# Graph network layer: padding the stationaries of the turn and the projection to 128 rows and columns

## What was changed

Three buffers get a wider name. The K and V weights and the turned rows get 64 more partitions, and the picked pieces get 64 more columns; all of these are set to zero once, at the start. The turn's stationary for piece k is now 128 columns: piece k and what lies next to it, which is piece k + 1 or, for the last, the zeros. Its product has 128 rows in PSUM, and ScalarE reads the first 64, which are the same as before. The projection's stationary and moving operand have 128 rows, of which the last 64 are zero.

```diff
--- before.py
+++ after.py
@@ -168,7 +168,8 @@
         eps_col = sb("eps_col", [P, 1])
         eps2_col = sb("eps2_col", [P, 1])
         zeros = sb("zeros", [P, D])
-        wqkv_sb = sb("wqkv_sb", [D, 3 * D])
+        wqkv_wide = sb("wqkv_wide", [P, 3 * D])
+        wqkv_sb = wqkv_wide[0:D, :]
         wo_sb = sb("wo_sb", [D, D])
         ff1w_sb = sb("ff1w_sb", [D, FF])
         ff2w_sb = sb("ff2w_sb", [P, 2, D])
@@ -202,8 +203,9 @@
         x1_space = sb("x1_space", [P, NT, D])
         x1_sb = x1_space[0:NP, :, :]
         x1_flat = x1_space[:, :, :].rearrange("p t d -> p (t d)")
-        turned_sb = x1_flat[0:D, 0:P]
-        picked_sb = x1_flat[:, P:P + PIECES3 * D // 2].bitcast(BF16)
+        turned_sb = x1_flat[:, 0:P]
+        picked_wide = x1_flat[:, P:2 * P].bitcast(BF16)
+        picked_sb = picked_wide[:, 0:PIECES3 * D]
         away_own = [x1_flat[0:NP, (2 + n) * 2 * P:(3 + n) * 2 * P].bitcast(BF16)[:, 0:len(OWN0) * P] for n in range(2)]
 
         hb_sb = x1_sb
@@ -253,7 +255,7 @@
         src_rows = [ps_spare[0], ps_node[1]]
         src_rows_own = ps_node[1][0:NP, 0:len(OWN0) * P]
         picked_ps = ps_spare[0][:, 0:PIECES3 * D]
-        turned_ps = ps_spare[1][0:D, 0:P]
+        turned_ps = ps_spare[1][:, 0:P]
         projected_ps = ps_spare[1][:, P:2 * P]
 
 
@@ -684,7 +686,7 @@
                 if not (first and below == 0):
                     pe.wait_ge(turned_kept, below)
                 for k in range(PIECES3):
-                    ins = nc.tensor.matmul(turned_ps, picked_sb[:, k * D:(k + 1) * D], ident_b[:, :],
+                    ins = nc.tensor.matmul(turned_ps, picked_wide[:, k * D:(k + 2) * D], ident_b[:, :],
                                            start=(k == 0), stop=(k == PIECES3 - 1))
                 ins.then_inc(turned, 1)
 
@@ -696,7 +698,7 @@
                 pe.wait_ge(turned_kept, below + 1)
                 if not (first and below == 0):
                     pe.wait_ge(own_kept, below)
-                nc.tensor.matmul(projected_ps, turned_sb, wqkv_sb[:, D:3 * D], start=True, stop=True
+                nc.tensor.matmul(projected_ps, turned_sb, wqkv_wide[:, D:3 * D], start=True, stop=True
                                  ).then_inc(projected, 1)
 
             def edges0(r, first, last_round):
@@ -968,7 +970,7 @@
                 act.wait_ge(turned, below + 1)
                 if not (first and below == 0):
                     act.wait_ge(projected, below)
-                nc.scalar.activation(turned_sb, turned_ps, ACT.Identity, bias=cols_sb[:, 1:2], scale=cols_sb[:, 0:1]
+                nc.scalar.activation(turned_sb[0:D, :], turned_ps[0:D, :], ACT.Identity, bias=cols_sb[:, 1:2], scale=cols_sb[:, 0:1]
                                      ).then_inc(turned_kept, 1)
 
             def keep_projected(r, b, first, last):
@@ -1149,6 +1151,9 @@
                 dve.wait_ge(dve_chain, done[0])
 
             nc.vector.memset(weT_sb[:, :], 0.0).then_inc(blocks_cleared, 1)
+            nc.vector.memset(wqkv_wide[D:P, :], 0.0)
+            nc.vector.memset(turned_sb[D:P, :], 0.0)
+            nc.vector.memset(picked_wide[:, PIECES3 * D:], 0.0)
             nc.vector.memset(eps_col[:, :], EPS)
             nc.vector.memset(eps2_col[:, :], EPS * EPS)
             nc.vector.memset(zeros[:, :], 0.0)
```

## The program it belongs to

```python
h = relu(layernorm(x))
xn = layernorm(h, ln1_g, ln1_b)
Q, K, V = xn @ w_q, xn @ w_k, xn @ w_v          # N x 4 heads x 16
alpha = (Q[row] * K[col]).sum(-1) / sqrt(16)    # row = src, col = dst as the caller names them
a_exp = exp(alpha)
out = segment_sum(V[col] * a_exp / denom[row], row)
x = x + (h + out @ w_o + feed_forward)
# second layer: relu(h[src] + edge_attr @ We.T + be), summed by dst, then two products
```

## Where the time went without the edit

| what | value |
|---|---|
| median of 3 runs | 989.69 us (988.13 to 990.13) |
| the profiled execution's own time | 988.12 us |
| its span in the profile | 986.3 us |
| mean granted TensorE clock | 0.953 |
| TensorE matmul busy | 886.5 us, 90% |
| TensorE weight load busy | 768.3 us, 78% |
| VectorE busy | 831.2 us, 84% |
| ScalarE busy | 535.2 us, 54% |
| GpSimd busy | 657.6 us, 67% |
| chain that ended last, largest shares | DVE 35%, issue 21%, POOL 21%, PE 14% |

### Profiler output for the unedited kernel

The page is one execution under the profiler, slowest core; times in us unless marked ns, Lnnn a source line. Parts: engine busy times, 40 slices in busy tenths (PEclk is TensorE's granted clock), DMA queues, the critical chain, the costliest instruction groups (busy, mean ns, idle before and its releaser), DMA issues.

```text
span 986.3 us, 31634 instructions
## 1 busy us (share of the span) xinstructions
PE 886.5 (90%) x8449; PEld 768.3 (78%) x8449; DVE 831.2 (84%) x2896; ACT 535.2 (54%) x1415; POOL 657.6 (67%) x679
## 2 busy tenths in 40 slices
PE   3569999999999999999979759999999999999888
PEld 2458989888988898998967558888877877877764
DVE  7458999999999999999858779999998989999862
ACT  3335555555555555555523556666666656666551
POOL 8187777777777777777311077777777777777760
PEclk9669999999999999999979869999999999999997
DMA  5544555454545554545100112222222222222211
GB/s 104 156 99 106 118 117 120 114 116 115 117 116 116 116 114 112 114 113 115 34 1 1 34 33 49 47 46 43 46 43 45 44 45 44 44 46 44 42 25 33
DMA packets 149282, 73.66 MB, mean 75 GB/s; under 512 B 109441, under 2 KB 137553, under 8 KB 149241
## 3 DMA queue, kind: packets, MB, share of 16 engines
q1 hardware_dynamic: 127961, 40.37, 18.5%
q0 software_dynamic: 21280, 32.80, 15.0%
HBM read 68.91 MB, written 4.14 MB: 74 GB/s over the span
## 4 chain that ended last, share of the span: by engine, by line
DVE 35%; issue 21%; POOL 21%; PE 14%; DVEq 5%; ACT 2%; DMA 1%; SPq 1%; POOLq 1%; ACTq 0%
POOL kv L527 21%; DVE acc L1294 6%; DVE ff_space L1269 5%; DVE columns L1269 5%; DVE alpha L1328 4%; DVE prod L1320 3%; DVE acc L1491 2%; PE ps_spare L670 2%; DVE ff_space L1436 2%; DVEq L1286 2%; DVE vals L1337 1%; PE ps_edge L821 1%; DVE columns L1436 1%; PE ps_edge L642 1%; DVE collect L1279 1%
## 5 line engine op out<-in xcount | busy, mean ns | idle before, releaser
L527 POOL DMA_INDIRECT kv<-kv_table,idx x338 | 329.8, 976 | 122.9 <-issue 97.6
L527 POOL DMA_INDIRECT kv<-h_table,idx x312 | 298.6, 957 | 125.5 <-issue 93.6
L1294 DVE TENSOR_TENSOR acc<-acc,ps_sum 68x128 f32 x416 | 118.2, 284 | 30.4 <-issue 15.0
L821 PE MATMUL ps_edge<-kv_sb,ff_space 125*128 125x192 bf16 x1300 | 118.3, 249 | 17.5 <-ACT kv_sb L1082 10.8
L821 PEld LDWEIGHTS ps_edge<-kv_sb,ff_space 125*128 125x128 bf16 x1300 | 109.9, 99 | 28.9 <-issue 11.7
L1101 ACT ACTIVATE apart<-iota_w,minus_rel 128x128 bf16<-128x128 f32 x416 | 131.3, 386 | 0.0
L1491 DVE TENSOR_TENSOR acc<-acc,ps_sum 64x128 f32 x416 | 118.6, 285 | 14.8 <-PE ps_sum L845 1.3
L734 PE MATMUL ps_sum<-collect,vals 128*68 128x128 f32 x832 | 113.3, 279 | 16.3 <-DVE vals L1337 16.3
L821 PE MATMUL ps_edge<-kv_sb,columns 125*128 125x192 bf16 x1300 | 115.9, 246 | 7.0 <-DVE columns L1436 7.0
L821 PEld LDWEIGHTS ps_edge<-kv_sb,columns 125*128 125x128 bf16 x1300 | 108.0, 98 | 17.3 <-DVE columns L1436 11.3
L642 PE MATMUL ps_edge<-qwin,spread 128*128 128x64 f32 x832 | 106.8, 272 | 13.4 <-DMA qwin<-q_table 13.2
(11 more groups left out here) (236 smaller groups left out, 1428.9 us busy)
## 6 DMA issues: line engine op xcount, KB each, us to landing
drow<-rel_table SPq DMA_DIRECT2D x104, 128.0 KB
qwin<-q_table SPq DMA_DIRECT2D x416, 32.0 KB
ea<-in_eaT SPq DMA_DIRECT2D x416, 16.0 KB
kv<-kv_table,idx POOLq DMA_INDIRECT x338
kv<-h_table,idx POOLq DMA_INDIRECT x312
idx<-in_srcg SPq DMA_DIRECT2D x208, 2.0 KB
out<-h_sb SPq DMA_DIRECT2D x6, 125.0 KB
kv_table<-kv_sb SPq DMA_DIRECT2D x1, 728.0 KB
```

What stands on the lines that cost most here:

```text
L527: pool.indirect_dma_start(out=kv[b][:, j, 0:width], out_offset=None, in_=table, in_offset=bass.IndirectOffsetOnAxis(ap=idx[b][:, j:j + 1], ...
L821: last = nc.tensor.matmul(bank[:, 0:PIECES3 * D], hot[b // BATCH][:, t, (b % BATCH) * P:(b % BATCH + 1) * P], h_pieces[:, t, :, :].rearran ...
L1294: nc.vector.tensor_tensor(window, window, ps_sum[b % 2][0:VD, j * P:(j + 1) * P], ALU.add).then_inc(added, 1)
```

## Measured

The kernel now needs 0.68% more time.

The changed kernel took 996.52 us (median of 20 runs, 989.56 to 1000.32) against 988.52 us for the kernel before (20 runs, 984.58 to 991.43): a ratio of 1.0068, with a 95% interval of 1.0047 to 1.0090. It is slower by 0.7%. (The ratio is not the quotient of the two medians, which would be 1.0081.) Nine of the 20 executions took 989.56 to 992.43 us and eleven 996.40 to 1000.32, with none between. The profiled one took 990.71 us and is of the first group; its span is 988.9 us.

What follows compares the result with a forecast made beforehand. The prediction took VectorE, with GpSimd close behind, as the bound of the first edge stage. Only about 0.5 us in the ramp came off: 989.7 - 0.5 is about 989.2 us, range 984.5 to 992.0.

Steps and rivals of the forecast that it cites:

- VectorE bounds the stage, GpSimd is close behind, and TensorE follows: First edge stage: VectorE busy 91.4 of 100 us sets the pace, GpSimd close behind, TensorE following within a few per cent.
- Narrow stationaries idle TensorE 0.16 us for each own tile: First edge stage: weight loads before turn and projection idle TensorE 0.16 us per own tile, 12 us over 78.
- 0 to 12 us leave TensorE, but the path that sets the end loses hardly any of it: First edge stage: TensorE gets back up to 12 us, padding adds no instruction, the end gains only about 0.5 us.
- The way to slower: First edge stage: wider loads and full-array passes cost TensorE 0.3 us per own tile, giving about 999 us; slower 0.11.
- The ramp: Start of the stage, where pick, turn and projection still follow each other: about 0.5 us gained.

## Review

### Why the prediction was wrong

The prediction was no change, 989.2 us, with a range of 984.5 to 992.0 us; the kernel took 996.52 us and is slower, with a ratio of 1.0068 (1.0047 to 1.0090) to the kernel before.

**Main cause.** The change makes TensorE quicker where it isn't the bound, and the time set free becomes one wait of 1.5 to 2.1 us in every four groups, where there had been 0.2 to 0.9 us. After some of these waits the granted clock falls from 2.4 to 1.2 GHz. In the changed kernel's profile this happened in six places of the first edge stage, against none before; the long ones stretched a pick from 2.23 to 3.57 us and a round of eight groups from 33.5 to 35 us. In that profile the 88 groups between the ninth and the 97th took 4.55 us longer, in another execution 7.65 us. In a round with a long stretch VectorE, which sets the pace, waited 0.8 us for ScalarE and 0.7 us for TensorE, 1.5 of the 1.65 us that the round was longer. When twelve dummy matmuls were put into that wait, with all wide stationaries kept, the clock stayed at full speed in the whole stage and the kernel took 988.08 us, a ratio of 0.9993 (0.9966 to 1.0019) to the kernel before. About 0.6 us of the change's loss are another thing: the second of the eleven rounds took 34.03 us instead of 33.44, and 34.05 us with the wait filled and the clock at 1.00.

The Trainium skill, page "TensorE: Matmul & The Clock Gate", section "A second HAM failure mode: psum-queue depth-cycling", tells of a kernel whose TensorE idles briefly between groups of matmuls often enough for the clock to go back and forth between its two levels. The trace here agrees: waits of 1.5 to 2.1 us, with TensorE over 90% busy in the mean, were followed by stretches at 0.50.

**VectorE bounds the stage, GpSimd is close behind, and TensorE follows: right as far as it was tested.** A round without a low clock takes 33.4 to 33.8 us before and 33.5 to 34.1 us after (the last, shorter one 32.7 in both). TensorE's saved time brought nothing. No run tells VectorE's and GpSimd's part from each other.

**Narrow stationaries idle TensorE 0.16 us for each own tile: mis-sized.** The prediction counted only the idle time ahead of the weight loads, and so up to 12 us for the 78 own tiles. From the start of the pick to the start of the sums TensorE took 2.86 us before and 2.48 after, so 0.38 us, or some 30 us for 78 (an estimate). The Trainium skill, page "TensorEngine Tiling (Array Packing)", section "Key Properties", says that a change of tiling mode drains TensorE. The trace agrees as far as it reaches: the 0.16 us of idle time ahead of the weight loads of the turn and the projection disappear when the shape stays the same. That the rest of the 0.38 us is the same thing is not shown.

**"0 to 12 us leave TensorE, but the path that sets the end loses hardly any of it", and nothing is added: the step that failed.** It took time freed off the critical path to be free of consequences. The trace of the kernel before already had TensorE waiting 9.8 us for vals in 18 pieces, and the prediction didn't ask where the freed time would go, and gave the clock no term. It goes all into one place, since TensorE runs in order and is held once in four groups; 3 x 0.38 = 1.14 us on top of 0.2 to 0.9 us gives 1.3 to 2.0 us, near the 1.5 to 2.1 us that are seen. Then the granted clock fell, and a long stretch of 0.50 made its round 1.3 to 2.1 us longer.

**The way to slower: the right side, the wrong mechanism.** It was wider loads and full arrays that cost TensorE 0.3 us for each own tile, 999 us; no row gave the 0.3 us, and no run shows it. The load of a turn's stationary took 98 ns after the change and 108 ns before, that of the projection 191 and 184, and TensorE's busy time fell by 19 us. With the twelve matmuls in the wait and every wide stationary kept, the ratio to before was at most 1.0019, so the wide arrays as such can't cost the 0.7%. The chance for slower, 0.11, was much too low.

**The ramp: about 0.5 us gained, lost in the spread.** The ninth group's vals came at 103 to 110 us in the eight profiles without an order by kernel (109.4 before, 107.4 and 104.6 in two executions of the change). In the six profiles that record the clock of the first 69 us, they came at 103.2 to 104.6 us where its mean was 0.80 and at 107.4 to 109.5 us where it was 0.70.

**What stays open.** What decides after which wait the clock falls is not shown: waits of up to 1.40 us with the twelve matmuls put in were followed by no fall, waits of 1.1 to 1.2 us with the turn alone wide were, and of the waits of 1.9 us in the changed kernel some were and some weren't. With 22 instead of 25 pick matmuls and narrow stationaries the waits reached 1.6 us and the clock fell four times, but only once for long, and the kernel took 988.61 us, ratio 1.0016 (0.9987 to 1.0046); that idle time alone makes this kernel slower by 0.7% is therefore not shown from that side. Eleven of the change's 20 executions took 996.4 to 1000.3 us, and none of these was profiled: that they hold more long stretches is likely, but not seen. The profiled ones took 990.71 and 992.05 us.

### What to carry to other kernels

Before taking work off TensorE where another engine sets the pace, find the wait that will take up the time, and how long it becomes; look there at the granted clock in windows of a few microseconds. A slice of the page can hide a fall: in the changed kernel one long stretch made a digit 8 and the other left both of its slices at 9. A saving that pools in one wait can be worse than none; here 0.83 us of filler in the wait undid the loss, and it may be that the narrow stationaries had been a filler without anybody's meaning it. And a mean of idle time says little: 9.8 and 19.1 us in 300 us went with a steady clock, 14.8 and 24.1 us did not.

### What the runs showed of the hardware

- The granted clock fell while TensorE was busy over 90% of the time, after single waits of 1.1 to 2.1 us.
- Rounds of 33.5 us with a short stretch of low clock were longer by nothing to 0.65 us, those with a long one by 1.3 to 2.1 us.
- A turn and a projection with stationaries of 64 columns or rows cost TensorE 0.38 us more than with 128, more than twice the idle time that the weight loads show (0.16 us). Only the turn padded saved 0.11 us, only the projection 0.17 us.
- A turn's bfloat16 stationary of 128 columns loaded no slower than one of 64: 98 against 108 ns.
- Clock records can be missing: in two profiles the first 69 us read 1.00, while the matmuls took the 415 and 524 ns that they take at 0.50.
